# A mixture-of-experts layer in 32 runs of one batch and one expert, with the second product turned round

## The chip, the core and the metric

The kernel runs on one core of a Trainium2 chip. The metric is the time of the device in microseconds, a median over several executions. The engines are TensorE (PE: matmuls; its weight loads are PEld), VectorE (DVE), ScalarE (ACT), GpSimd (POOL) and SyncE (SP), which here only issues DMAs.

## The reference, cut to what matters

Two transformer layers on x of 2 batches x 2048 tokens x 256 channels, each with adaptive normalisation. Layer 0 is a linear attention and then the expert layer that the change is about:

```python
def _L0_ffn_ref(x, router_w, w1, b1, w2, b2):       # x: 2 x 2048 x 256, 8 experts, hidden 1024
    capacity = max(1, int(Sz * CAP_FACTOR / E) + 1) # 513
    scores = softmax(einsum('bsd,ed->bse', x, router_w), axis=-1)
    gate_vals, sel_idx = top_k(swapaxes(scores, 1, 2), capacity)   # each expert picks 513 tokens of each batch
    tokens = x[b_idx, sel_idx]
    h = gelu(einsum('becd,edh->bech', tokens, w1) + b1[None, :, None, :], approximate=False)
    y = einsum('bech,ehd->becd', h, w2) + b2[None, :, None, :]
    gated = y * gate_vals[..., None]
    return zeros_like(x).at[b_idx, sel_idx].add(gated)
```

The result times a row `gb` of its batch is added to x. Layer 1 follows (MLPs for q, k, v, a causal product, a normalisation, then a feed-forward of the best expert of each token); its arithmetic isn't changed.

## The kernel before

The program is written by engine: every engine has its own list of instructions, in the order in which the code issues them, and waits on semaphores by hand. There is no planner. The stages in the order of time are: layer 0's attention (to about 292 us), a search for each expert's threshold (15 rounds of a count on VectorE and a matmul), the lists of picked tokens, the first FFN, layer 1's attention, its lists, its feed-forward.

**Lists (lines 1101 to 1123, 539 to 545, 1646 to 1656).** Each picked token has a slot among the 1026 of its expert (513 of batch 0, then 513 of batch 1). A loop over the 32 tiles of 128 tokens builds one-hot matrices: VectorE compares the slot's low digit with 0 to 113 (`hot_lo`, 8 experts x 114) and its high digit with 0 to 8 (`hot_hi`), GpSimd multiplies `hot_hi` with five payloads (token number in two parts, gate in three bf16 parts: `hot_pay`), and TensorE sums eight matmuls into one bank. From that bank VectorE makes `slot_tok` (token numbers) and `slot_gate`, in the layout that the indirect DMAs of GpSimd want: one token number on each of 114 partitions. The payload of gates is made at lines 1003 to 1009, ahead of the search.

**First FFN (24 runs).** An expert's 1026 rows are three runs of 342, each of three blocks of 114 rows; the middle run holds rows of both batches, so `modulate_picked` (lines 1127 to 1141) and `gb_mix` cut it. For a run GpSimd gathers three blocks from `norm_dram` (line 557). TensorE turns them (`turn_picked`, line 1664), VectorE modulates and splits them in `pT_hi` and `pT_lo`, TensorE does the first product: for each of 8 parts m of the hidden size six matmuls with standing W1 (w_hi and w_lo) and 342 moving columns (line 1682), in four banks in turn. ScalarE applies Gelu twice (lines 719 and 723: rounded, and in full), VectorE subtracts (`hid_lo`, line 1182). In the second product (lines 1697 and 1702) the hidden rows stand, 114 columns of them, and W2 moves with 256 columns: 24 matmuls for each block, 72 a run, and y comes out with the rows on the partitions. VectorE adds b2 (line 1199), multiplies with gate and row (line 1205), and GpSimd adds the rows to `acc_dram` (line 571); before each new expert it waits until all earlier additions have landed.

**Weights.** SyncE loads an expert's W1 and W2 (1 MB each, one buffer `w_raw`) once the previous split is done (`w_lo_made`). ScalarE rounds them to `w_hi` in four pieces after the second run of an expert (line 701), VectorE makes `w_lo` in four pieces (line 1147) in the third run.

**Behind the FFN.** `next_layer_rows` and the statistics of x's first tiles stand on VectorE between the last blocks of the last run. x comes back from `acc_dram` in four parts (line 413); the first two wait for all but the last run's additions.

Of the kernel before, what the change touches and what calls it, by code (L numbers as in the profile page):

```python
# [13 lines left out]
def program(nc, d, out):  # L14

    f32, bf16, f16, f32r = mybir.dt.float32, mybir.dt.bfloat16, mybir.dt.float16, mybir.dt.float32r
    i32, u32 = mybir.dt.int32, mybir.dt.uint32
# [16 lines left out]
    RB = 114  # L34
    NB0 = B * CAP // RB
    JB = 3
    RN = JB * RB
    assert NB0 * RB == B * CAP
# [4 lines left out]
    with ctx:  # L43
# [7 lines left out]
        norm_dram = nc.dram_tensor("norm_dram", [B * N, C], f32).ap()  # L51
# [83 lines left out]
        b1_col = sb("b1_col", [P, E, M], on=l0f)  # L135
        b1_now = sb("b1_now", [P, 2, M], on=l0f)
        b2_row = sb("b2_row", [P, E, C], on=l0f)
        gb_mix = sb("gb_mix", [P, 3, C], on=l0f)
        gb_part = sb("gb_part", [P, C], on=l0f)
        slot_tok = sb("slot_tok", [P, E, NB0], u32, on=l0f)  # L140
        slot_gate = sb("slot_gate", [P, E, NB0], on=l0f)
        low_half = sb("low_half", [P, 2], on=l0f)

        l0s = ExitStack()
        probT = sb("probT", [P, B, P], on=l0s)
        above = sb("above", [P, B, P], on=l0s)
        equal = sb("equal", [P, B, P], on=l0s)
        rank = sb("rank", [P, B, P], on=l0s)
        slot = sb("slot", [P, B, P], on=l0s)
        hi_T = sb("hi_T", [P, B, P], on=l0s)  # L150
        count_out = sb("count_out", [P, 3, B, P], bf16, on=l0s)
        count = sb("count", [P, 3, B], bf16, on=l0s)
        need = sb("need", [P, B], on=l0s)
        ident_b = sb("ident_b", [P, E], on=l0s)
        same_e = sb("same_e", [P, P], bf16, on=l0s)
        before_e = sb("before_e", [P, P], bf16, on=l0s)
        digit_f = sb("digit_f", [P, 3, B], on=l0s)
        digit_i = sb("digit_i", [P, 3, B], i32, on=l0s)
        took = sb("took", [P, 3, B], i32, on=l0s)
        took_xor = sb("took_xor", [P, B], i32, on=l0s)  # L160
        floor_i = sb("floor_i", [P, B], i32, on=l0s)
        next_i = sb("next_i", [P, 3, B], i32, on=l0s)
        cand = sb("cand", [P, 3, B], i32, on=l0s)
        lo_tok = sb("lo_tok", [P, T, E], bf16, on=l0s)
        hi_tok = sb("hi_tok", [P, T, E], bf16, on=l0s)
        NP0 = 5
        pay = sb("pay", [P, T, E, NP0], bf16, on=l0s)
        gate_rest = sb("gate_rest", [P, T, E], on=l0s)
        iota_lo = sb("iota_lo", [P, P], bf16, on=l0s)
        iota_hi = sb("iota_hi", [P, 40], bf16, on=l0s)  # L170
        hot_lo = sb("hot_lo", [P, 4, E, RB], bf16, on=l0s)
        hot_hi = sb("hot_hi", [P, 4, E, NB0], bf16, on=l0s)
        hot_pay = sb("hot_pay", [P, 4, E, NB0, NP0], bf16, on=l0s)
        packed = sb("packed", [P, E, NB0, NP0], on=l0s)
        l0s.close()
        picked = sb("picked", [P, 2, JB, C], on=l0f)
# [4 lines left out]
        y_b2 = sb("y_b2", [P, 2, C], on=l0f)  # L181
        y_out = sb("y_out", [P, 2, JB, C], on=l0f)
        mag1 = sb("mag1", [P, B, 2, C], on=l0f)
# [28 lines left out]
        l1a = ExitStack()  # L212
        midT = sb("midT", [P, 3, K, GN], on=l1a)
        score = sb("score", [P, 2, P], on=l1a)
        xa = sb("xa", [P, GT, C], on=l1a)
        aT = sb("aT", [P, K, GN], on=l1a)
# [97 lines left out]
        RUNS = JB * E  # L314
        assert (JB - 1) * RN >= CAP
# [1613 lines left out]
```

## Time and profile before

| | |
|---|---|
| median of 3 executions | 1492.21 us (1492.04 to 1493.51) |
| the profiled execution: its time, its span | 1493.06, 1491.3 us |
| PE busy, clock granted in the mean | 87%, 0.917 |
| DVE, ACT, POOL busy | 60%, 36%, 30% |
| one run of the first FFN, 24 in all | 16.65 us |

The span is that from the first to the last instruction; the time of the execution has some more around it. Busy shares are means over stages that differ much, so the stages are read one by one, in windows. In the rows below a name before `<-` is the tile written, those behind it are read, numbers of buffers are left out; L1682 is line 1682 of the kernel before. TensorE's clock is given as a share of 2.4 GHz: 0.50 is 1.2 GHz.

### The profile page before, as it was taken

The numbers are of one execution on the slowest core, as the hardware profiler recorded it, in microseconds if no ns is written. First come the engines' busy times: TensorE is split into PE (matmuls) and PEld (weight loads), VectorE is DVE, ScalarE is ACT, GpSimd is POOL, SyncE is SP. The second block draws the span as 40 slices with busy tenths as digits, with TensorE's granted clock in tenths as the row PEclk, the third lists the DMA queues.
The fourth block names the chain that finished last, engine by engine and source line by source line (L and its number), as shares of the span: only waits on it lengthen the run. The fifth ranks groups of instructions, "written<-read, shape, count | busy, mean of one in ns | idle before, by whom it ended". The sixth has DMA issues, their size and how long they took to land.

```text
span 1491.3 us, 23453 instructions
## 1 busy us (share of the span) xinstructions
PE 1300.1 (87%) x7694; PEld 1086.4 (73%) x7695; DVE 901.7 (60%) x2516; ACT 543.7 (36%) x1054; POOL 448.2 (30%) x341
## 2 busy tenths in 40 slices
PE   7988898643569999999999899999995299999996
PEld 4566456522469999999999566666664189999996
DVE  4477456789957576657665427777768633333332
ACT  3322232210026554665455232222220155555552
POOL 1001000104855566656553201111101123333332
PEclk9999799865579999999999899999998599999998
DMA  6002000310033444344433710000000622212220
GB/s 236 1 1 93 21 1 29 126 45 0 0 97 57 85 101 98 50 92 99 100 50 74 268 79 29 29 29 28 28 29 27 253 71 33 33 32 35 36 34 10
DMA packets 81087, 94.63 MB, mean 63 GB/s; under 512 B 24608, under 2 KB 72240, under 8 KB 78720
## 3 DMA queue, kind: packets, MB, share of 16 engines
q1 hardware_dynamic: 43584, 67.50, 12.8%
q0 software_dynamic: 37440, 26.32, 11.2%
q8 instruction: 35, 0.57, 0.2%
q14 instruction: 28, 0.23, 0.0%
HBM read 64.24 MB, written 30.31 MB: 63 GB/s over the span
## 4 chain that ended last, share of the span: by engine, by line
PE 65%; issue 21%; DVE 10%; ACT 1%; DMA 1%; POOL 1%; DVEq 0%; POOLq 0%; ACTq 0%; SPq 0%
PE bank L1682 12%; PE bank L1865 9%; PE bank L1888 9%; PE bank L1697 9%; PE bank L1731 6%; PE bank L1702 4%; DVE hot_lo L1105 2%; PE bank L1820 2%; PE bank L1824 2%; PE bank L1740 2%; PE bank L1747 2%; PE bank L1735 2%; DVE count_out L1018 1%; PE bank L1664 1%; PE bank L1826 1%
## 5 line engine op out<-in xcount | busy, mean ns | idle before, releaser
L492 POOL TENSOR_TENSOR rstd<-var_eps,half 128x4 f32<-128x4 f32 x48 | 57.7, 1203 | 555.6 <-DVE var_eps L874 555.6
L719 ACT ACTIVATE hid_hi<-bank,b_now 128x342 fp32r<-128x342 f32 x192 | 105.4, 549 | 181.0 <-PE bank L1682 181.0
L571 POOL DMA_INDIRECT acc_dram<-y_out,slot_tok x72 | 148.2, 2058 | 72.0 <-DVE y_out L1205 50.1
L1182 DVE TENSOR_TENSOR hid_lo<-hid,hid_hi 128x342 fp32r<-128x342 f32 x192 | 97.9, 516 | 82.4 <-ACT hid L723 81.6
L1865 PE MATMUL bank<-oT,w_now 128*128 128x128 f32 x1248 | 147.3, 277 | 0.0
L1865 PEld LDWEIGHTS bank<-oT,w_now 128*128 128x128 f32 x1248 | 144.1, 194 | 0.1
L1888 PE MATMUL bank<-e_w,o_midT 128*128 x624 | 141.0, 379 | 0.0
L1697 PE MATMUL bank<-w_hi,hid_hi 128*114 128x256 f32 x576 | 140.4, 283 | 0.0
L1697 PE MATMUL bank<-w_lo,hid_hi 128*114 128x256 f32 x576 | 138.7, 280 | 0.0
L797 ACT ACTIVATE o_midT<-bank,o_b 128x128 f32<-128x128 f32 x312 | 85.0, 382 | 132.9 <-DVE o_b L1440 123.3
L1682 PE MATMUL bank<-pT_hi,w_hi 128*128 128x342 f32 x384 | 124.3, 324 | 2.9 <-DVE pT_lo L1140 2.9
L1888 PEld LDWEIGHTS bank<-e_w,o_midT 128*128 128x128 f32 x624 | 115.7, 190 | 14.1
L1682 PE MATMUL bank<-pT_lo,w_hi 128*128 128x342 f32 x384 | 124.0, 323 | 0.0
L1682 PE MATMUL bank<-pT_hi,w_lo 128*128 128x342 f32 x384 | 123.2, 321 | 0.0
L557 POOL DMA_INDIRECT picked<-norm_dram,slot_tok x72 | 87.0, 1209 | 111.6 <-PE bank L1664 92.2
L629 POOL DMA_INDIRECT y_dram<-o_out,slot_to x39 | 61.8, 1585 | 181.3 <-DVE o_out L1471 181.3
L723 ACT ACTIVATE hid<-bank,b_now 128x342 f32<-128x342 f32 x192 | 103.9, 541 | 0.4 <-DVE hid_lo L1182 0.4
L1697 PEld LDWEIGHTS bank<-w_hi,hid_hi 128*114 128x114 f32 x576 | 101.8, 177 | 0.0
L1697 PEld LDWEIGHTS bank<-w_lo,hid_hi 128*114 128x114 f32 x576 | 101.8, 177 | 0.0
L1463 DVE TENSOR_TENSOR o_y<-bank,o_b 128x256 f32<-128x256 f32 x39 | 16.6, 425 | 122.9 <-PE bank L1888 122.9
L1731 PE MATMUL bank<-aT,a_w 128*128 128x512 f32 x192 | 86.3, 607 | 2.2 <-ACT aT L754 2.2
L784 ACT ACTIVATE w_now<-e_w 128x2048 f32 x39 | 76.2, 1956 | 18.9 <-DVE id_sum L1423 18.6
(303 smaller groups left out, 2591.9 us busy)
## 6 DMA issues: line engine op xcount, KB each, us to landing
w_raw<-L_ffn_w_in SPq DMA_DIRECT2D x16, 1024.0 KB, 7.6
e_w<-ew_in SPq DMA_DIRECT2D x16, 1024.0 KB, 15.3
feat_dram<-feat_n SPq DMA_DIRECT2D x8, 514.0 KB, 3.5
norm_dram<-xn SPq DMA_DIRECT2D x8, 512.0 KB, 3.0
acc_dram<-X SPq DMA_DIRECT2D x8, 512.0 KB, 3.8
y_dram<-X SPq DMA_DIRECT2D x8, 512.0 KB, 2.9
X<-L_attn_x_in SPq DMA_DIRECT2D x1, 2048.0 KB, 17.6
X<-acc_dram SPq DMA_DIRECT2D x1, 2048.0 KB, 8.7
```

The lines of the kernel that those rows point to most:

```text
L557: nc.gpsimd.indirect_dma_start(out=picked[0:RB, q % 2, j], out_offset=None, in_=norm_dram, in_offset=bass.IndirectOffsetOnAxis(ap=slot_tok ...
L571: nc.gpsimd.indirect_dma_start(out=acc_dram, out_offset=bass.IndirectOffsetOnAxis(ap=slot_tok[0:RB, blk // NB0, blk % NB0:blk % NB0 + 1], ...
L719: nc.scalar.activation(hid_hi[:, m], bank[2 + m % 4][:, 0:RN], ACT.Gelu, bias=b1_now[:, v, m:m + 1]).then_inc(hid_hi_made, 1)
L723: nc.scalar.activation(hid[:, m % 4], bank[2 + m % 4][:, 0:RN], ACT.Gelu, bias=b1_now[:, v, m:m + 1]).then_inc(hid_made, 1)
L784: nc.scalar.activation(w1_now[:, u], e_w1[:, bass.ds(e, 1)].rearrange("p e k f -> p (e k) f"), ACT.Copy).then_inc(w1_copied, 1)
L797: nc.scalar.activation(o_midT[:, u, m], bank[1 + m // 2][:, (m % 2) * P:(m % 2 + 1) * P], ACT.Relu, bias=o_b1[:, u, m:m + 1]).then_inc(o_m ...
L1182: nc.vector.tensor_tensor(hid_lo[:, m], hid[:, m % 4], hid_hi[:, m].bitcast(f32), ALU.subtract).then_inc(hid_lo_made, 1)
L1682: last = nc.tensor.matmul(bank[2 + m % 4][:, 0:RN], w[:, v, 0, k * F + m * P:k * F + (m + 1) * P], p[:, s % 2, k], start=k == 0 and n == 0 ...
L1697: nc.tensor.matmul(to, hid_hi[:, m, j * RB:(j + 1) * RB], w[:, v, 1, m * C:(m + 1) * C], start=m == 0 and w is w_hi, stop=False)
L1731: last = nc.tensor.matmul(bank[2 + i % 2][:], a_w1[:, a, k, m * P:(m + 1) * P], aT[:, k], start=k == 0, stop=k == K - 1)
L1865: last = nc.tensor.matmul(bank[1 + m // 2][:, (m % 2) * P:(m % 2 + 1) * P], w1_now[:, u, k, m * P:(m + 1) * P], oT1[:, u, k], start=k == 0 ...
L1888: last = nc.tensor.matmul(bank[5 + u][:, 0:C], o_midT[:, u, m], e_w2[:, bass.ds(e, 1), m].rearrange("p e c -> p (e c)"), start=m == 0, sto ...
```

## The change

The 8 x 2 pairs of expert and batch become visits, batch 0 first, each of 2 runs of 258 rows, three blocks of 86. Rows behind the 513th of a pair are padding: their gather reads a row that exists, their addition is dropped by the bounds check. Each expert's weights are loaded, rounded and split twice.

```diff
-    RB = 114
-    NB0 = B * CAP // RB
-    JB = 3
+    RB, JB, RE = 86, 3, 2
     RN = JB * RB
+    RUNS = B * E * RE
+    VISITS = B * E
+    AC, CC = 32, 17
+    LIST = AC * CC
```

The lists hold token numbers only. The slot is cut in digits of 32 and 17; ScalarE multiplies the one-hot of the low digit with the token number; two tiles a step. The sums are copied out, stored to memory by SyncE and loaded again as rows of 86 slots; TensorE turns these to 86 partitions. Batch 0's list goes after ten of 16 steps. The gate is stored as columns 256 to 263 of `norm_dram` (two DMAs) and comes with each gathered row (`gate_f`).

```diff
+            def over_experts(hot_of, iota, n, of, step):
+                return nc.vector.tensor_tensor(hot_of[:, step % 2].rearrange("p t e h -> p (t e) h"),
...
+            def list_step(step):
+                if step >= 2:
+                    dve.wait_ge(packed_ready, step - 1)
+                    dve.wait_ge(ci_hot, TP * (step - 1))
+                over_experts(hot_c, iota_c, CC, lo_tok, step).then_inc(c_hot, 1)
+                over_experts(hot_a, iota_a, AC, hi_tok, step).then_inc(a_hot, 1)
...
+            for step in range(T // TP):
+                list_step(step)
+                if step == TB // TP + 1:
+                    list_packed(0)
+            list_ids(0, bank[0][0:RB, 0:E * RE * JB])
+            list_packed(1)
...
+            def number_rows(n):
...
+                for a in range(TP):
+                    nc.scalar.activation(hot_ci[:, n % 2, a], hot_c[:, n % 2, a], ACT.Identity, scale=id_col[:, TP * n + a:TP * n + a + 1]).then_inc(ci_hot, 1)
...
+            def turn_lists(b):
+                sp.wait_ge(packed_step, b + 1)
+                for k in range(4):
+                    sp.dma_start(list_to[b, k], packed[AC * k:AC * (k + 1), b, :, k]).then_inc(list_out, 16)
+                sp.wait_ge(list_out, 64 * (b + 1))
+                for e in range(E):
+                    sp.dma_start(ids[e * RE * JB:(e + 1) * RE * JB, b], list_from[b, e, 0:RE * RN].rearrange("(j p) -> j p", p=RB)).then_inc(list_in, 16)
```

In the second product W2 stands (128 x 128) and the hidden rows move, 258 columns; y comes out with its channels on the partitions. ScalarE adds b2 and copies it (`finish_y`), TensorE turns it back block by block while the next run's first product goes on (`turn_y`), VectorE multiplies with gate and row in one operation (`add_rows`). The first product has three banks instead of four.

```diff
+            def turn_y(q, u, j, to):
+                for c in range(K):
+                    last = nc.tensor.transpose(to[:, c * P:(c + 1) * P], yT[:, u, c, j * RB:(j + 1) * RB], ident[:])
+                last.then_inc(yt_ready, 1)
+            Y_BANK = [bank[5][0:RB, 0:C], bank[5][0:RB, C:2 * C], bank[5][0:RB, 0:C]]
...
+                        for m in range(M):
+                            if m >= 3:
+                                pe.wait_ge(hid_made, M * q + m - 2)
...
+                            if not (at and q == 0):
+                                for j in {2: (0, 1), 5: (2,)}.get(m, ()):
+                                    if j == 0:
+                                        pe.wait_ge(yT_made, K * q)
...
+                                    if not (at and q == 1 and j < 2):
+                                        pe.wait_ge(f_made, JB * (q - 1) + (0, 0, 2)[j])
+                                    turn_y(q - 1, (s + 1) % 2, j, Y_BANK[j])
...
+                        for m in range(M):
+                            pe.wait_ge(hid_hi_made, M * q + m + 1)
+                            for c in range(K):
+                                at_c = slice(m * C + c * P, m * C + (c + 1) * P)
                                 for w in (w_hi, w_lo):
+                                    nc.tensor.matmul(bank[6 + c][:, 0:RN], w[:, v, 1, at_c], hid_hi[:, m], start=m == 0 and w is w_hi, stop=False)
```

```diff
+            def add_rows(q, u, b, j, since, bank_of):
+                dve.wait_ge(yt_ready, JB * q + (2, 2, 3)[j])
+                if j == 0:
+                    dve.wait_ge(gate_copied, q + 1)
+                    wait(dve, scattered[u], 16 * JB * since)
+                nc.vector.scalar_tensor_tensor(y_out[0:RB, u, j], bank_of, gate_f[0:RB, u, j:j + 1], row[0:RB, 0, b, 3],
+                                               ALU.mult, ALU.mult).then_inc(f_made, 1)
...
+                            if not (at and q == 0):
+                                yb = (q - 1) // (RUNS // B) if at else b
+                                for j in {3: (0, 1), 5: (2,)}.get(m, ()):
+                                    add_rows(q - 1, (s + 1) % 2, yb, j, 2 * i + (s - 1) // 2, Y_BANK[j])
```

On ScalarE the rounding of the next weights stands after the first run of a visit. On VectorE the order in a run is: eight `hid_lo` with the `add_rows` of the run before between them, the modulation of the next run, two pieces of the weight split; `finish_rows(1)` stays behind the first run. GpSimd's gather waits for the whole modulation of the run whose buffer it takes. Of x, the first three parts are loaded back once batch 0's additions have landed; `next_layer_rows`, the statistics and the normalisation of the first tiles stand between the last `hid_lo` and the last run's `add_rows`.

## Rows read from the trace of the kernel before

**Rows 1.** The page: busy time by engine; the chain that ended last, shares by engine.

```profile
PE 1300.1 (87%) x7694; PEld 1086.4 (73%) x7695; DVE 901.7 (60%) x2516; ACT 543.7 (36%) x1054; POOL 448.2 (30%) x341
...
PE 65%; issue 21%; DVE 10%; ACT 1%; DMA 1%; POOL 1%; DVEq 0%; POOLq 0%; ACTq 0%; SPq 0%
```

**Rows 2.** Windows: busy us (count) of PE, PEld, DVE, ACT, POOL; clock, DMA share, GB/s.

```profile
355.00:412.00 57.00, 29.83 (x254) 26.82 (x254) 55.74 (x64) 0.00 (x0) 47.84 (x32) 0.50 0.00 0
...
612.36:812.20 199.84, 199.84 (x1516) 199.64 (x1514) 131.50 (x244) 102.61 (x204) 111.46 (x67) 1.00 0.39 81
```

**Rows 3.** Timeline, list stages of both layers: start, length, engine, line, operation [idle before].

```profile
386.75 1.10 DVE L1105 TENSOR_TENSOR hot_lo<-iota_lo,lo_tok 128x912 bf16<-128x912 bf16 x1
...
386.88 0.94 PE L1655 MATMUL bank<-hot_pay,hot_lo 128*114 128x45 bf16 x8 [0.82 <-POOL hot_pay L543]
...
1177.10 0.47 DVE L1407 TENSOR_TENSOR hot_id<-hot_block,tok_id 128x312 f16<-128x312 f16 x1
```

**Rows 4.** Chain that ended last, search to first run: start, length, what.

```profile
294.75 0.48 DVE pay L1003
...
296.91 0.51 DVE probT L1011
...
354.20 0.34 DVE lo_tok L1095
...
415.54 1.37 POOL picked L557
...
427.36 9.54 PE bank L1682 x48
```

**Rows 5.** The same chain in the first FFN, two neighbouring runs.

```profile
595.87 7.58 PE bank L1682 x48
...
604.04 1.90 PE bank L1697 x16
...
612.52 7.58 PE bank L1682 x48
```

**Rows 6.** Timeline of one run, from the end of its first hidden part.

```profile
613.15 0.32 PE L1682 MATMUL bank<-pT_hi,w_lo 128*128 128x342 f32 x1
...
613.51 0.55 ACT L719 ACTIVATE hid_hi<-bank,b_now 128x342 fp32r<-128x342 f32 x1 [5.25 <-PE bank L1682]
...
613.95 0.54 ACT L723 ACTIVATE hid<-bank,b_now 128x342 f32<-128x342 f32 x1
...
614.52 0.52 DVE L1182 TENSOR_TENSOR hid_lo<-hid,hid_hi 128x342 fp32r<-128x342 f32 x1 [0.91 <-ACT hid L723]
```

**Rows 7.** Timeline, single places of layer 1, and one issue of SyncE.

```profile
860.49 1.04 PE L1717 MATMUL bank<-ident,xa 128*128 128x128 f32 x8
...
1149.33 1.66 DVE L1223 SCALAR_TENSOR_TENSOR a_out<-bank,mean,l_row 128x256 f32<-128x256 f32 x4
...
430.36 0.41 SPq L392 DMA_DIRECT2D w_raw<-L_ffn_w_in  x1
```

**Rows 8.** Groups by line: count, busy us, mean ns of one, idle before.

```profile
L1147 DVE TENSOR_TENSOR w_lo<-w_raw,w_hi 128x1024 fp32r<-128x1024 f32 x32 | 38.3, 1220 | 0.7
...
L701 ACT ACTIVATE w_hi<-w_raw 128x1024 fp32r<-128x1024 f32 x32 | 31.2, 1060 | 0.0
```

**Rows 9.** DMA issues: count, KB each, mean us to landing.

```profile
w_raw<-L_ffn_w_in SPq DMA_DIRECT2D x2, 1024.0 KB, 9.6
...
c_sb<-cT_in SPq DMA_DIRECT2D x2, 2.0 KB, 1.7
```

**Rows 10.** The chain again, from the last run to layer 1's projection.

```profile
826.42 0.67 DVE l_row L1171 x2
...
830.57 1.06 POOL rstd L492
...
835.86 12.98 PE bank L1731 x24
```

**Rows 11.** Timeline, the last eight matmuls of the first FFN.

```profile
827.17 1.11 PE L1702 MATMUL bank<-w_hi,hid_lo 128*114 128x256 f32 x8
```

More of the change, by code:

```diff
@@ L134, in program @@
         w_lo = sb("w_lo", [P, 2, 2, K * F], f32r, on=l0f)
[L135 to L176, printed above, removed]
+        picked = sb("picked", [P, 2, JB, C + E], on=l0f)
         pT = sb("pT", [P, K, RN], on=l0f)
@@ new lines, in _, with finish_y @@
+            act.wait_ge(r_const, 3)
+            for n in range(T // TP):
+                number_rows(n)
+            def finish_y(q, v, u):
+                for c in range(K):
+                    act.wait_ge(f_ready, K * q + c + 1)
+                    if not (isinstance(q, int) and q < 2):
+                        act.wait_ge(yt_ready, JB * (q - 1))
+                    nc.scalar.activation(yT[:, u, c], bank[6 + c][:, 0:RN], ACT.Identity, bias=b_now[:, v, M + c:M + c + 1]).then_inc(yT_made, 1)
@@ L717, in expert_runs, with visits @@
+            def visits(i):
+                for v in range(2):
+                    x = 2 * i + v
+                    act.wait_ge(b1_made, x + 1)
+                    for r in range(RE):
+                        q, s = 4 * i + RE * v + r, RE * v + r
+                        if not (first_pair(i) and s == 0):
+                            finish_y(q - 1, v if r else 1 - v, (s + 1) % 2)
                         for m in range(M):
                             act.wait_ge(hid_ready, M * q + m + 1)
-                            nc.scalar.activation(hid_hi[:, m], bank[2 + m % 4][:, 0:RN], ACT.Gelu,
-                                                 bias=b1_now[:, v, m:m + 1]).then_inc(hid_hi_made, 1)
@@ L733, in _ @@
+            visits(0)
+            with act.Fori(1, VISITS // 2 - 1) as i:
+                visits(i)
+            visits(VISITS // 2 - 1)
+            finish_y(RUNS - 1, 1, 1)
             act.wait_ge(a_in, 16 * 11)
@@ new lines, in visits @@
+                        if at and q == 0:
+                            list_ids(1, bank[5][0:RB, 0:E * RE * JB])
+                        if r == 0 and not (at and x == VISITS - 1):
+                            next_bias((x + 1) % E if at else x + 1 - E * b, 1 - v)
+                        if not last:
+                            q1 = q + 1
+                            x1 = x + r
+                            modulate_picked(q1, (s + 1) % 2, x1 % E if at else x1 - E * b, x1 // E if at else b)
+                        if not (at and x == VISITS - 1):
+                            split_weights(x + 1, 1 - v, ((0, 1), (2, 3))[r])
@@ new lines, in visits @@
+                        if at and q == 0:
+                            finish_rows(1, mag1[:])
+            half_visits = VISITS // B // 2
+            visits(0, 0)
+            with dve.Fori(1, half_visits - 1) as i:
+                visits(i, 0)
+            visits(half_visits - 1, 0)
+            visits(half_visits, 1)
+            with dve.Fori(half_visits + 1, 2 * half_visits - 1) as i:
+                visits(i, 1)
+            visits(2 * half_visits - 1, 1)
+            next_layer_rows()
@@ L1218, in scaled_norm @@
+            dve.wait_ge(x_back[0], 16)
+            ln_stats(tiles_of(0), NL0)
+            ln_apply(tiles_of(0), xa_tiles, NL0)
+            for j in range(JB):
+                add_rows(RUNS - 1, 1, 1, j, RUNS // 2 - 1, (Y_BANK + [bank[4][0:RB, 0:C]])[j if j < 2 else 3])
             def scaled_norm(tile, tmp, b, scale, add, to, n, k, *before):
@@ new lines, in visits @@
+                        for m in range(M):
+                            pe.wait_ge(hid_lo_made, M * q + m + 1)
+                            for c in range(K):
+                                last = nc.tensor.matmul(bank[6 + c][:, 0:RN], w_hi[:, v, 1, m * C + c * P:m * C + (c + 1) * P], hid_lo[:, m], start=False, stop=m == M - 1)
+                                if m == M - 1:
+                                    last.then_inc(f_ready, 1)
+            visits(0)
+            with pe.Fori(1, VISITS // 2 - 1) as i:
+                visits(i)
@@ L1756, in _ @@
             turn_x(NL0)
+            pe.wait_ge(yT_made, K * RUNS)
+            pe.wait_ge(f_made, JB * (RUNS - 1))
+            for j in range(JB):
+                turn_y(RUNS - 1, 1, j, Y_BANK[j] if j < 2 else bank[4][0:RB, 0:C])
             pe.wait_ge(a_in, 16 * 11)
```

418 lines of the change are left out of this document (193 added, 225 removed).

## The prediction

> **What bounds the kernel now.** I read first the busy times of the engines and the chain that ended last [rows 1]: TensorE works 87% of the span and carries most of the chain. The windows by stage [rows 2] then show two very different stages where the change falls. In the list stage (355 to 412 us) TensorE is on the lower clock, no DMA moves, and VectorE and GpSimd alternate. In the first FFN (12 runs in 612.36:812.20) TensorE is busy all of the 199.84 us, at clock 1.00, and VectorE and ScalarE are busy 66% and 51%. So what the change takes from the list stage counts in full, and in the FFN each TensorE instruction counts in full, while other engines cost something only where TensorE comes to wait for them.
>
> The FFN's pace stands in the chain [rows 5]: a run starts at 595.87 and the next at 612.52, 16.65 us. Of it 48 matmuls of 342 columns take 7.58 (158 ns each), 16 of 256 columns 1.90 (118 to 119 ns each; 72 of them are 8.5), and what is left, about 0.55, is six transposes (93 ns each).
>
> **The list stage, removed and added.** The loop over 32 token tiles ended at about 412 after its start behind lo_tok at 354.54 [rows 3, 4]; the first gather started at 415.54, 61.0 us after the loop began. One tile takes 57/32 = 1.76 to 1.78 us, in a ring of hot_hi, hot_pay on GpSimd and eight matmuls (0.94 us) [rows 3]. Four products for `pay` ahead of the search go too: 294.75 to 296.91, 2.1 us on the chain [rows 4].
> The new loop has 16 steps. On VectorE each has comparisons of 272 and of 512 elements (16 expert columns times 17 and 32). The rows at 912 elements (1.10 us) and 312 (0.47) [rows 3] give 1.04 ns an element: 0.43 and 0.68, less about 0.08 by which neighbours overlap, 0.95 to 1.1 a step. ScalarE's two products of 136 elements and four matmuls (0.5 by the eight in 0.94) close a ring over two steps, about 1.9 long, so it fits into two steps too. I take 1.03 a step, 16.5 us. Ends: 0.95 x 16 = 15.2; if the ring takes as long as the present one, 28.
> The list of batch 0 is copied out after ten steps, at 10.3 + 0.4 = 10.7 us. SyncE issues four stores (0.41 and a gap each [rows 7]); the last starts at 12.1. A small transfer landed in 1.7 us [rows 9]; these go to memory in 68-byte pieces, so 1.7 to 3 each: landed at 13.9. Eight loads then start every 0.47 us, the last at 17.2, landed at 19.0. A transpose, its drain and three VectorE operations on 48 elements: 1.4. The first gather starts at 20.4 instead of 61.0. Gain 40.6, with `pay` 42.7; the conversion for the first run has 258 columns instead of 342, 0.4 less: **43.1 us**, so the first product starts at 427.36 - 43.1 = 384.3. Ends: 34 (slow loop or slow round trip) and 46. The trip for batch 1 lies beside the first gathers and the first product of run 0. The stores of the gates (two, beside layer work) and the later load of expert 0 are covered by the search (296.91 to 354.20 [rows 4]).
>
> **The FFN's matmuls.** There are 32 runs of 96 matmuls of 258 columns, 792,576 columns, against 24 runs with 48 x 342 + 72 x 256 = 836,352. Moving columns take 342/2.4 = 142.5 and 256/2.4 = 106.7 ns at the upper clock; the rows show 158 and 118, in both cases 1.107 times that. By this ratio 258 columns take 119.0 ns, and 96 take 11.43 us. The other reading is a fixed 15.4 ns for a 128-column stationary load (the old second product had one of 114 columns): 107.5 + 15.4 = 122.9 ns, 11.80 us. I take 119, since one ratio explains both rows.
> By the Trainium skill ("TensorE: Matmul & The Clock Gate", section "Back-to-back issue gap") the isolated gap is N/2.4 + 2.5 ns, and in a stream of loads and matmuls both operations set the spacing. The first half would give 145 ns at 342 columns and 110 at 258, 0.9 us less a run; the trace's 158 disagrees with it, and the second half of the rule is the reading with 122.9, a rival below.
> Transposes of the gathered rows: six of 86 columns, 0.43 by columns, 0.56 if the 128-column load sets them; 0.50. New: six transposes of yT, moving 128 columns; eight such took 1.04 us from the first start to the last end, 0.109 us apart [rows 7]: 0.65. Together a run is 11.43 + 0.50 + 0.65 = 12.58 us without waits. 32 x 12.58 = 402.6 against 24 x 16.65 = 399.6. So the standing W2 saves 20 us of columns, and the transposes back (32 x 0.65 = 21 us) spend it: by TensorE alone a draw.
>
> **The new wait in each run.** Take a run's first matmul as 0, six matmuls of one m are 0.714 us. From the last matmul's slot (613.31, one 0.158 slot after 613.15) to ScalarE's start at 613.51 is 0.20; hid_hi to hid is 0.44 apart; hid lasts 0.54 and VectorE starts 0.03 behind it [rows 6]. For 258 columns I take 0.36 apart, 0.47 long and 0.43 for hid_lo (ends: the 342-column values, and their 258/342). m = 2 ends at 2.14; four yT transposes (finish_y was done by about 1.0) end at 2.58; m = 3 ends at 3.29; its hid_hi starts at 3.49, hid at 3.85, ends at 4.33; hid_lo 4.36 to 4.77; then the two add_rows, 0.415 apart by four such from a bank in 1.66 us and 0.485 long [rows 7]: done at 5.65. TensorE has finished m = 5 at 4.72 and must wait for both before it turns the third block, because that block goes to the bank just read: it restarts at 5.70, a stall of **0.98 us** (ends 0.6 and 1.5). Behind the waiting transposes stand m = 6 and 7, then the transposes of the next run (needed by VectorE only at about 9) and the second product. m = 7 ends at 7.35, the picked transposes at 7.85, the second product at 13.57. With three banks instead of four, m waits for hid of m - 3, ready 0.3 us before it is needed: free, with little in hand.
> VectorE: its busy time was 10.96 us a run [rows 2] with a third of four splits of 1.22 [rows 8]; now two of the four splits fall in every run (2.44), 258 columns scale the rest down to about 7.5, and it ends its run at about 13.8, 1.6 us before the next hid_lo is due. ScalarE: 16 Gelus at 0.36 to 0.44, two for yT, and four weight copies of 1.06 [rows 8] every second run: 9 to 12 of 13.57. GpSimd: 111.46 us for 67 issues, 1.66 each; six a run are 10.
>
> **Weight loads, twice as many.** Visit x + 2 is loaded after w_lo of x + 1, at 0.2 us into visit x + 1; the pair landed 9.6 us after issue in this stage [rows 9], so at 10.3. ScalarE wants it after its last Gelu at 8.5, waits, and ends its copies (4 x 0.97) at 14.2, 0.6 late for the next finish_y. The yT transposes' gap absorbs half: 0.25 us x 15 visits, 4 us. Before, the copy came one and a half runs after its load and was free.
>
> **Ends of the FFN.** Run 0 meets the lower clock: 9.54 for its 48 matmuls [rows 4], not 7.58, so 11.43 + 0.50 + 1.96 = 13.9 without yT. finish_rows (four operations on 512 elements and two on 1024, which a split of 1024 bounds at 1.22 [rows 8]; I take 0.69 and 0.82) stays after run 0 on VectorE, 4.4 us, now in a 13.6 us run behind list_ids and two splits: hid_lo starts 3.7 late in run 1 and the wait there grows by 2.3. Sum: 13.9 + 31 x 13.57 + 2.3 + 4 = 440.9 us; end at 384.3 + 440.9 = 825.2, before 827.17 + 8 x 0.118 = 828.1 [rows 11]: 2.9 earlier.
> The tail: before, next_layer_rows started at 826.42, the reciprocal root at 830.57 and the projection at 835.86 [rows 10], 7.8 after the last matmul. Now batch 0's rows are back early, and that chain starts once hid_lo of the last run is done, 9.0 into the run; 4.15 later comes the root, 5.3 later the projection: 18.4, which is 4.8 after the last matmul. Gain 3.0. The last y's transposes fit in between.
>
> **Sum.** -2.9 - 3.0 = -5.9 us. Against the profiled execution (1493.06 with a span of 1491.3) that is 1487.2; it lies 0.85 above the median of the runs, 1492.21, so I say 1486.3 for the median. The change pays for 31 stalls (30 us) and late weights with what the lists give.
>
> **Rivals.** A. The 128-column load adds a fixed 15.4 ns: 32 x 0.37 = 11.8 us more, 1498, slower than before. For it: the stationary operand of the second product grows from 114 to 128 columns and 342 columns show just that difference. Against: the ratio 1.107 in both. It decides from 121 ns on (5.9 us over 3072 matmuls is 1.9 ns each).
> B. The stall at the third yT block is not there or half as long (ScalarE and VectorE shorter than scaled): 15 to 30 us less, 1457 to 1471. For it: ends above; against: six steps in series, each from a row.
> C. The lists' way through memory or the slower ring: 7 to 10 us of the gain gone, 1495.
> D. Weights land later than 10 us after issue, or VectorE falls behind: every further us costs about 15 us, or the stall is 1.5: 1502 to 1520. For it: three transfers now meet in a shorter run. Against: scatters start only at 5.4 us of a run, so the load meets fewer of them.
>
> **Chances.** Forecast (1481 to 1491.5) 0.42; A 0.18; B 0.15; C 0.10; D 0.15. Range: 1464 to 1508 leaves out half of B's far end and of D's. The likeliest case's own range is 1481 to 1491. Faster by over 0.2% (3 us, what a measurement here can tell from none): 0.40 of the forecast, B, a little of C, 0.57. Within: 0.11. Slower: A, D and the rest, 0.32.
>
> **What would show it.** First product near 384; the first gather near 375; list steps of 1.03 us. Runs of 13.6 us with one idle stretch of TensorE of about 1 us before every third yT block, released by y_out; matmuls 119 ns apart (122.9: A). ScalarE's weight copies waiting for the load and ending 0.6 into the next run. The projection 4.8 us after the last FFN matmul. Wrong, if the idle stretch stands elsewhere, or runs take over 13.8 us.

## The result and the profile after

The changed kernel takes 1521.05 us (median of 4 runs, 1515.64 to 1525.3) against 1492.48 for the kernel before on the same chip (1492.04 to 1493.51): 1.0188 times the time, 95% interval 1.015 to 1.0227. It is slower by 1.9%, where 1486.3 was predicted; 1521 also lies outside the range. The profiled execution took 1525.3 us with a span of 1523.6.

The page of the changed kernel: busy times, packets, and the chain by engine, to be read against [rows 1].

```profile
PE 1303.7 (86%) x7938; PEld 1081.4 (71%) x7939; DVE 888.0 (58%) x2583; ACT 625.4 (41%) x1310; POOL 565.4 (37%) x352
...
DMA packets 152464, 111.39 MB, mean 73 GB/s; under 512 B 85921, under 2 KB 141745, under 8 KB 150225
...
PE 50%; issue 24%; DVE 10%; DMA 8%; ACT 5%; POOL 1%; SPq 0%; POOLq 0%; DVEq 0%; ACTq 0%
...
L572 POOL DMA_INDIRECT acc_dram<-y_out,put_tok x96 | 249.2, 2596 | 72.9 <-issue 32.3
...
L562 POOL DMA_INDIRECT picked<-norm_dram,pick_tok x96 | 152.7, 1590 | 113.3 <-issue 101.6
```

TensorE's busy time is the same to 4 us, as forecast. What is new: DMA and ScalarE are on the chain (8% and 5%), and GpSimd is 117 us busier. Its issues are not only more numerous (96 and 96 against 72 and 72): a gather costs 1590 ns of GpSimd and an addition 2596, where the kernel before paid 1209 and 2058 (rows at the end of this section).

**The list stage** does what it should. The chain of the changed kernel (start, length, what):

```profile
361.28 0.68 DVE hot_a L1117
361.97 0.22 DVE packed L1131
...
363.52 1.80 DMA list_dram<-packed
...
367.69 1.33 DMA ids<-list_dram
...
371.12 2.94 POOL picked L562
...
376.12 5.12 DMA picked<-norm_dram,pick_tok
...
381.37 1.11 PE bank L1699 x6
```

List steps stand 0.95 us apart, the first gather is at 371.12, and the first product started at 384.91 instead of 427.36 [rows 4]: 42.4 us earlier. Note the 5.12 us that the last of three gathers took to land.

**A run.** The starts of the first product of each run in TensorE's timeline are 31 distances. Run 0 took 14.22 us and the fifteen even runs after it 13.60 to 13.63; the fifteen odd ones took 15.45 to 18.41, 45.3 us over 13.6 in all. One wait of TensorE in run 6 and one in run 7 (timeline):

```profile
483.16 0.42 PE L1705 MATMUL bank<-ident,yT 128*86 128x128 f32 x2 [0.74 <-DVE y_out L1197]
494.79 0.63 PE L1705 MATMUL bank<-ident,yT 128*86 128x128 f32 x4 [1.39 <-ACT yT L731]
```

The chain of waits ahead of the second of them, and ScalarE's timeline:

```profile
477.65 0.37 SPq L389
...
478.12 11.89 DMA w_raw<-L_ffn_w_in
```

```profile
490.03 3.90 ACT L702 ACTIVATE w_hi<-w_raw 128x1024 fp32r<-128x1024 f32 x4 [4.12 <-DMA w_raw<-L_ffn_w_in]
493.84 0.82 ACT L731 ACTIVATE yT<-bank,b_now 128x258 f32<-128x258 f32 x2
```

The first row is the stall that was forecast, 0.74 us of idle TensorE ahead of a third block of y. The second is a new one: the second half of the weights lands 11.9 us after its issue, ScalarE stands 4.12 us in front of it, its copies end at 493.9, and only then comes yT, for which TensorE waits. Not all of the 45.3 us is waiting. Two odd runs in windows (busy us of PE, PEld, DVE, ACT, POOL; then clock, DMA share, GB/s):

```profile
549.50:566.49 16.99, 14.59 (x111) 14.12 (x110) 11.53 (x20) 10.80 (x22) 13.53 (x8) 0.90 0.29 36
610.56:626.87 16.31, 13.32 (x110) 12.65 (x109) 11.40 (x20) 10.11 (x22) 13.91 (x7) 1.00 0.30 38
```

In the first of them TensorE stood still for 2.38 us before the yT transposes at 554.18; from 555.32 to 558.54 its products then started 0.215 us apart instead of 0.12, the pace of 1.2 GHz. Seven of the fifteen odd runs had a granted clock of 0.81 to 0.91 like this one, and TensorE was busy in them for 14.6 to 15.6 us where the others have 13.3: about 10 of the 45.3 us.

Over the FFN ScalarE's wait for the weights is the third longest, and the additions and gathers take long to land. Waits in 385:866 (us in total, times, longest), then DMA issues in 385:840 (count, KB, us to landing):

```profile
ACT w_hi L702 <- DMA w_raw<-L_ffn_w_in: 69.5, 15, 5.6
...
PE bank L1705 <- ACT yT L731: 28.3, 15, 2.8
```

```profile
w_raw<-L_ffn_w_in SPq DMA_DIRECT2D x30, 1024.0 KB, 9.5
picked<-norm_dram,pick_tok POOLq DMA_INDIRECT x90, 5.8
acc_dram<-y_out,put_tok POOLq DMA_INDIRECT x87, 8.2
```

No wait of TensorE for a gather stands among the waits of this stretch. GpSimd's groups (count, busy us, mean ns) and the DMA issues of the kernel before in 385:820; [rows 9] had only one pair of these loads:

```profile
L571 POOL DMA_INDIRECT acc_dram<-y_out,slot_tok x69 | 142.4, 2064 | 62.9 <-DVE y_out L1205 41.3 <-issue 19.8 <-DMA acc_dram<-y_out,slot_tok 1.8
L557 POOL DMA_INDIRECT picked<-norm_dram,slot_tok x72 | 87.0, 1209 | 111.6 <-PE bank L1664 92.2 <-issue 15.2 <-DVE y_b L1123 4.1
```

```profile
w_raw<-L_ffn_w_in SPq DMA_DIRECT2D x14, 1024.0 KB, 7.6
picked<-norm_dram,slot_tok POOLq DMA_INDIRECT x72, 3.7
acc_dram<-y_out,slot_tok POOLq DMA_INDIRECT x69, 5.5
```

These landing times are medians over a group, and a weight load is issued in two halves. The second halves by themselves, first the kernel before (L392), then the changed one (L390):

```profile
DMA to landing us min/median/max: 7.2/11.3/12.0
DMA to landing us min/median/max: 7.2/12.0/13.4
```

**The end of the FFN.** The last product ended at 865.6, 9.2 us ahead of the projection. Chain of the changed kernel:

```profile
850.55 9.67 DMA acc_dram<-y_out,put_tok
...
866.72 2.45 POOL acc_dram L572
...
869.87 1.04 POOL rstd L509
...
871.40 2.30 PE bank L1767 x8
```

The reciprocal root stands in GpSimd's queue behind run 30's additions, which waited for the landing of run 29's. The account against the kernel before: first product 42.4 us earlier, last FFN product 37.5 later (865.6 against 828.1), projection 38.9 later (874.8 against 835.9 [rows 10]), end of the span 32.3 later. So behind the projection 6.6 us came back, for which no step of the prediction stood; about 3.5 of them lie in stretches that the kernel before ran at a lower granted clock (windows 835.86:860.00 at 0.90 before against 874.80:899.00 at 0.97 after, and 1035.00:1060.00 at 0.93 before).

### The profile page after: what moved, and what is told of

It reads as the page before. It is cut to its first block, busy times and chain, and to the rows that moved or that the text cites. A ratio compares the mean times of both kernels' runs of the same rounds, so it can differ in the third digit from the quotient of the medians.

```text
span 1523.6 us, 24609 instructions
## 1 busy us (share of the span) xinstructions
PE 1303.7 (86%) x7938; PEld 1081.4 (71%) x7939; DVE 888.0 (58%) x2583; ACT 625.4 (41%) x1310; POOL 565.4 (37%) x352
## 2 busy tenths in 40 slices
DMA packets 152464, 111.39 MB, mean 73 GB/s; under 512 B 85921, under 2 KB 141745, under 8 KB 150225
## 3 DMA queue, kind: packets, MB, share of 16 engines
q0 software_dynamic: 93504, 27.17, 12.8%
## 4 chain that ended last, share of the span: by engine, by line
PE 50%; issue 24%; DVE 10%; DMA 8%; ACT 5%; POOL 1%; SPq 0%; POOLq 0%; DVEq 0%; ACTq 0%
PE bank L1919 9%; PE bank L1942 9%; DMA w_raw<-L_ffn_w_in 6%; PE bank L1781 5%; PE bank L1727 5%; PE bank L1750 4%; PE bank L1874 2%; PE bank L1754 2%; PE bank L1790 2%; PE bank L1797 2%; PE bank L1785 2%; PE bank L1878 2%; DVE count_out L1035 1%; ACT w_hi L702 1%; PE bank L1705 1%
## 5 line engine op out<-in xcount | busy, mean ns | idle before, releaser
L572 POOL DMA_INDIRECT acc_dram<-y_out,put_tok x96 | 249.2, 2596 | 72.9 <-issue 32.3
L562 POOL DMA_INDIRECT picked<-norm_dram,pick_tok x96 | 152.7, 1590 | 113.3 <-issue 101.6
L1212 DVE TENSOR_TENSOR hid_lo<-hid,hid_hi 128x258 fp32r<-128x258 f32 x256 | 107.3, 428 | 136.6 <-ACT hid L747 136.0
L1727 PE MATMUL bank<-pT_hi,w_hi 128*128 128x258 f32 x512 | 156.6, 306 | 2.9 <-DVE pT_lo L1162 2.4
L1727 PE MATMUL bank<-pT_lo,w_hi 128*128 128x258 f32 x512 | 149.7, 292 | 0.0
L1727 PE MATMUL bank<-pT_hi,w_lo 128*128 128x258 f32 x512 | 149.7, 292 | 0.0
L743 ACT ACTIVATE hid_hi<-bank,b_now 128x258 fp32r<-128x258 f32 x256 | 125.0, 488 | 39.0 <-PE bank L1727 38.9
L1750 PE MATMUL bank<-hid_hi,w_hi 128*128 128x258 f32 x512 | 126.7, 289 | 0.0
L747 ACT ACTIVATE hid<-bank,b_now 128x258 f32<-128x258 f32 x256 | 125.4, 490 | 0.4 <-DVE hid_lo L1212 0.4
L1750 PE MATMUL bank<-hid_hi,w_lo 128*128 128x258 f32 x512 | 124.0, 282 | 0.0
```

Of the source, the lines that this page charges most:

```text
L562: nc.gpsimd.indirect_dma_start(out=picked[0:RB, q % 2, j], out_offset=None, in_=norm_dram, in_offset=rows_at(pick_tok, q, j)).then_inc(gat ...
L572: nc.gpsimd.indirect_dma_start(out=acc_dram, out_offset=rows_at(put_tok, q, j), in_=y_out[0:RB, q % 2, j], in_offset=None, bounds_check=B ...
L743: nc.scalar.activation(hid_hi[:, m], bank[2 + m % 3][:, 0:RN], ACT.Gelu, bias=b_now[:, v, m:m + 1]).then_inc(hid_hi_made, 1)
L747: nc.scalar.activation(hid[:, m % 4], bank[2 + m % 3][:, 0:RN], ACT.Gelu, bias=b_now[:, v, m:m + 1]).then_inc(hid_made, 1)
L1212: nc.vector.tensor_tensor(hid_lo[:, m], hid[:, m % 4], hid_hi[:, m].bitcast(f32), ALU.subtract).then_inc(hid_lo_made, 1)
L1727: last = nc.tensor.matmul(bank[2 + m % 3][:, 0:RN], w[:, v, 0, k * F + m * P:k * F + (m + 1) * P], p[:, s % 2, k], start=k == 0 and n == 0 ...
```

## The experiments

All times are medians of 4 runs or more beside runs of the kernel before on the same chip. The changed kernel was measured in a series of its own and spread over 10 us (1515.64 to 1525.3), so a difference of a few us to it says little. The first four asked about the late weights; the prediction's own term for them was 4 us.

**e1: loads without bytes.** After the first expert only 16 of 1024 columns of W1 and 4 of 256 of W2 are loaded.

> Of each expert's weights after the first only 16 columns of W1 and 4 of W2 are loaded (the rest of the buffer keeps expert 0's values); rounding and splitting stay. Theory (the odd runs wait because the second weight load lands 12 us after its issue, and ScalarE stands in front of it with finish_y behind): the odd runs fall from 15.4 to 18.4 us to 13.6, but for run 1, which keeps finish_rows (about 16); total 35 to 42 us less than the changed kernel, about 1482. Rival 1 (ScalarE's four copies and VectorE's two splits in each visit are too much work, whatever the load): odd runs stay above 15 us and the total within 8 us of the changed kernel.

Measured 1512.70 us, 1.0113 (1.0095 to 1.0131) of the kernel before: 8 us less than the change, not 39. The distances of its runs tell why: from run 2 to run 10 they are 13.54 to 13.65, without any odd excess, and then 14.42, 14.49, 17.19, 17.05... TensorE's waits in run 11 (timeline):

```profile
545.34 0.42 PE L1709 MATMUL bank<-ident,yT 128*86 128x128 f32 x2 [1.06 <-DVE y_out L1201]
547.52 0.67 PE L1703 MATMUL bank<-ident,picked 86*128 86x86 f32 x6 [0.32 <-DMA picked<-norm_dram,pick_tok]
```

The gathered rows are late. GpSimd has no reserve left: three gathers and three additions with 0.30 between any two are 3 x (1.59 + 2.60 + 0.60) = 14.4 us a run, more than the 13.6 that TensorE needs. The two runs by which the gathers are ahead cover the difference at first. So behind the loads stood a second bound.

**e2, e3, e4: order on ScalarE and TensorE.** e2 puts ScalarE's rounding and VectorE's splits behind a visit's second run; e3 turns the third y block after m = 7; e4 does both.

```
e2: if r == 0 and not (... VISITS - 1): round_weights   ->  if r == 1 ...
    split_weights(x + 1, 1 - v, ((0, 1), (2, 3))[r])    ->  ((), (0, 1, 2, 3))[r]
e3: {2: (0, 1), 5: (2,)} and {3: (0, 1), 5: (2,)}       ->  7: (2,)
```

> Rounding of the next weights and all four pieces of their split stand after the second run of a visit instead of the first; all loads in full. Theory: the load now has a run and a half, so ScalarE never waits for it; VectorE ends its second run 2.5 us later, which costs a few tenths a visit at the next first product; 32 to 40 us less than the changed kernel, 1481 to 1490. Rival 1 (too much work in front of finish_y): the work is only moved, total within 8 us of the changed kernel.

> The third block of y is turned and added after m = 7 instead of m = 5, the rest as in the changed kernel. Theory: the wait of 0.74 us idle (about 1.0 us a run) at the third block goes in the even runs (13.6 to 12.6), but the ring load, rounding, split, next load keeps its length, so odd runs get longer by most of what the even ones save: 3 to 15 us less. Rival 2 (the stalls add up independently): 31 us less, 1490. Rival 3 (GpSimd's issues, 13.5 us a run, are the bound): nothing.

> Both edits: rounding and splits after the second run, third block after m = 7. Theory with no other bound: runs of 12.6 us, 60 to 70 us less than the changed kernel, 1451 to 1461. Rival 3 (GpSimd issues 3 gathers of 1.43 + 0.3 and 3 additions of 2.46 + 0.3 us a run, 13.5 us): runs stay near 13.5 and the total is near that of the kernel with the first edit alone, 1480 to 1488.

e2: 1506.53 us (1.0075, 1.0058 to 1.0092). ScalarE's wait for the weights is gone (69.5 us to none), and the time falls by 14.5, not by the 32 to 40 expected. e3: 1518.45 (1.0169, 1.0136 to 1.0202): the undisturbed runs take 12.68 instead of 13.60, so the stall was worth 0.92 us a run, but most of the others grow, to 14 to 21. e4: 1503.31 (1.0070, 1.0049 to 1.0091), above both its theory (1451 to 1461) and its rival (1480 to 1488). Its TensorE at its best makes a run in 12.72 us, yet the FFN from first to last product takes 456 us, 14.2 a run, and that is GpSimd's price: 3 x (1.60 + 2.54 + 0.60) = 14.2. From GpSimd's timeline of e4, one run and the next gather; below, TensorE's wait for that run's gathers:

```profile
575.25 2.35 POOL L562 DMA_INDIRECT picked<-norm_dram,pick_tok  x1 [0.30 <-DVE pT_lo L1162]
...
580.15 1.43 POOL L562 DMA_INDIRECT picked<-norm_dram,pick_tok  x1 [0.30 <-issue]
...
585.13 2.57 POOL L572 DMA_INDIRECT acc_dram<-y_out,put_tok  x1 [0.30 <-issue]
588.00 2.43 POOL L572 DMA_INDIRECT acc_dram<-y_out,put_tok  x1 [0.30 <-issue]
590.74 1.48 POOL L562 DMA_INDIRECT picked<-norm_dram,pick_tok  x1 [0.30 <-issue]
```

```profile
589.20 1.04 PE L1699 MATMUL bank<-ident,picked 86*128 86x86 f32 x6 [4.96 <-DMA picked<-norm_dram,pick_tok]
```

Nearly every issue follows the one before with 0.30 between: 15.5 us for this run's six, and the engine does not rest. The theory that the late weights alone explain the miss had fallen; the question was now why an issue is so dear.

**e6, e8: blocks of 88 rows.** One number is changed: `RB, JB, RE = 86, 3, 2` becomes `88, 3, 2`, so a run has 264 columns. e6 is the changed kernel with that edit alone, e8 is e4 with it.

> The changed kernel with blocks of 88 rows instead of 86 (264 columns a run, RB = 88), nothing else. Theory: with e1 and e4 at hand, GpSimd is the second bound of the runs: an issue is 1.59 us (gather) or 2.6 us (addition) plus 0.3, 14.3 us a run, where the kernel before with 114 rows paid 1.21 and 2.06; and it is 86 rows that make it dear, since they divide badly over the DMA engines (716 packets an addition). With 88 rows the issues fall to those of before or lower (11.6 us a run), the additions land in 5 us instead of 7 to 13. TensorE's even runs grow by 6 columns in 258 (13.6 to 13.9 us). The waits for the weights stay, so the time falls little: 1505 to 1520 against 1521 of the changed kernel. Rival: the dearer issue comes from something else (the check of bounds in the addition, VectorE's work beside it); then issues stay at 1.59 and 2.6 and the time is 1525 to 1535, by the longer products.

> Kernel e4 (rounding of the weights and the third block of y late) with blocks of 88 rows. In e4 the runs that GpSimd didn't hold took 12.7 us; with 264 columns that is 13.0, and 3 x (1.21 + 2.06 + 0.6) = 11.6 us of issues lie beside it. Theory (86 rows are what makes the issues dear): 32 runs of 13.1 us from 385 us, the last product at 805, the projection 5 us behind: 1460 to 1470 us, faster than the kernel before. Rival (issues stay at 14.3 us a run): 1503 to 1512.

e6: **1476.34 us** (0.9896, 0.9879 to 0.9912), 45 us less than the change and 16 less than the kernel before; both theories had put it above 1500. e8: **1456.61** (0.9753, 0.9737 to 0.9769), below its expected 1460 to 1470. GpSimd's groups, the DMA issues, and ScalarE's copies of the weights in e6, 385:815:

```profile
L572 POOL DMA_INDIRECT acc_dram<-y_out,put_tok x91 | 148.6, 1633 | 150.3 <-DVE y_out L1197 132.0 <-issue 18.3
L562 POOL DMA_INDIRECT picked<-norm_dram,pick_tok x87 | 99.3, 1141 | 34.3 <-issue 26.2 <-DVE pT_lo L1162 8.1
```

```profile
w_raw<-L_ffn_w_in SPq DMA_DIRECT2D x28, 1024.0 KB, 7.3
acc_dram<-y_out,put_tok POOLq DMA_INDIRECT x91, 3.8
picked<-norm_dram,pick_tok POOLq DMA_INDIRECT x87, 3.3
```

```profile
L702 ACT ACTIVATE w_hi<-w_raw 128x1024 fp32r<-128x1024 f32 x60 | 58.6, 1048 | 11.1 <-DMA w_raw<-L_ffn_w_in 11.1
```

An addition of 88 rows costs 1633 ns where 86 cost 2602, and lands in 3.8 us instead of 8.2; a gather 1141 instead of 1584, landing in 3.3 instead of 5.8. And here is what the expectation of e6 had missed: the weights land in 7.3 us instead of 9.5, ScalarE's wait shrinks from 69.5 to 11.1 us in all, and from run 2 on even and odd runs take 13.78 to 13.83 and 13.73 to 13.80. So with 88 rows the late weights go as well, without any edit to their loading. The page counts 25920 packets in GpSimd's queue, against 93504 in the changed kernel. The last product's end to the projection is 4.3 us, and the first product starts at 379.36, 5.5 us earlier, as the first gathers take less time (2.80 instead of 5.12 us for the last).

**e9, e15: additions of 16 rows.** The number of additions stays, 70 of each block's 86 rows are left out; on e4 (e9) and on the changed kernel (e15).

> Kernel e4, but each addition into the accumulator in memory takes 16 rows of its block of 86 (the other 70 are left out); their number stays at 96, the gathers stay whole. Theory (GpSimd's issues and the landing of the additions bound e4): the additions get cheap in GpSimd and land early, TensorE's own pace of 12.7 to 12.9 us a run shows in all 32 runs, the last product ends at 797 us, the time is 1450 to 1462. If an issue costs the same whatever it moves (a fixed price): GpSimd stays at 14.2 us a run and the time at 1500. Rival (what is left of the weights' loads, or the gathers, bounds): 1480 to 1500.

> The changed kernel with additions of 16 rows in place of 86 (the other 70 left out), nothing else; gathers whole. Asks whether the additions are behind the late weights too. Theory A (the packets of the additions on few DMA engines hold up the loads): odd runs without a wait for the weights, 13.6 to 13.8 us, last product near 820, the time 1470 to 1478. Theory B (the loads are late by themselves, as the second of a pair was in the kernel before): odd runs still 15 to 16 us, 1495 to 1512.

e9: 1454.37 us (0.9750, 0.9732 to 0.9767), as the theory had it: from run 2 on even runs take 12.72 to 12.79 us and odd ones 12.94 to 13.19. e15: 1487.35 (0.9956, 0.9940 to 0.9971), between the two theories. From run 3 on its odd runs take 13.7 to 14.4 us; the weights land in 9.0 us and ScalarE still waits 37.6 in all. So the additions account for about half of that wait (69.5 to 37.6). The gathers, still of 86 rows and landing in 5.8 us, may account for most of what is left, as with 88 rows in both it was 11.1; no run changes the gathers alone.

**e10: without the gate columns.** On e4; rows of 1024 instead of 1056 bytes, the gate taken from a channel of the row.

> Kernel e4 with the eight gate columns left out of the stored rows: a row is 1024 bytes instead of 1056, the gather takes 256 columns and the gate is read from a channel of the row (so the gates differ from the reference's). Gather and its packets: 3 a row before (258 packets for 86 rows), 2 or fewer then. If GpSimd's price goes by packets, the gather falls from 1.59 to about 1.25 us, 96 of them 33 us, and the time to 1475 (GpSimd at 13.2 us a run). If it goes by the number of rows and how they spread over the DMA engines, the gather stays at 1.59 and the time at 1500 to 1504.

1505.89 us (1.0089, 1.0072 to 1.0106), a gather 1578 ns, and the same 93504 packets in GpSimd's queue. The eight columns cost nothing, and the packet count of a gather, which was to change, did not; so this run does not test a price by packets.

**e12: late y without late rounding, 88 rows.**

> Blocks of 88 rows (e6) and the third block of y after m = 7 (e3); the rounding of the weights stays where the change has it. In e6 no odd run waited for weights any more (13.73 against 13.82 us), and each run held one stall for y of 0.73 us. Theory (with 88 rows only TensorE and that stall are left): 32 runs of 12.95 to 13.2 us, the time is 1455 to 1462, as e8 or a little less. Rival (the weights' wait comes back once the runs are shorter): odd runs over 14 us, 1465 to 1476.

1456.66 us (0.9758, 0.9742 to 0.9775), as e8. Its runs take 12.81 to 13.36 us, but for the first and run 29 (14.33): with punctual loads the place of the rounding does not matter, and only e3's edit pays. Its window 390:780 has TensorE busy for 388.90 of 390.00 us at clock 1.00, as [rows 2] had it.

**e13, e14: what it is about 86.** A run's list starts 257 places behind the one before and 258 columns are multiplied. e13 gathers 88, 88, 88 rows and adds 88, 88, 81; e14 gathers 87, 87, 87 and adds 87, 87, 83. Both have e4's order.

```
RN, RS = 258, 257;  NB = (88, 88, 82);  NP = (88, 88, 81)    # rows turned, rows added
for r, j: ids[r * JB + j:E * RE * JB:RE * JB, b] <- list_from[b, :, r * RS + j * RB:r * RS + (j + 1) * RB]
```

> Kernel e8 with products of 258 columns in place of 264: a run's list starts 257 places behind the one before, its blocks are gathered as 88, 88 and 88 rows, multiplied as 88, 88 and 82, and added as 88, 88 and 81. The lists are read back by 6 transfers a batch in place of 8. TensorE: e9 has shown 12.73 and 13.1 us for such runs beside cheap additions, against 12.95 and 13.4 in e8: 32 x 0.27 = 9 us less, 1447 to 1453. What it tells of the blocks: the odd 81 = 9 x 9. If an issue's price goes by the number of DMA engines, the largest divisor of the rows up to 16 (81: 9; 88: 11; 86: 2), an addition of 81 rows stays near 1.6 us. If only multiples of 8 or even numbers of rows are cheap, it costs 2.4 us or more (32 x 0.8 us more on GpSimd, which has that time), and lands as late as with 86.

> As e13, with blocks of 87, 87 and 84: gathers of 87 rows (3 x 29), additions of 87, 87 and 83 (prime). By the theory of the divisor an issue over 3 engines or 1 is as dear as one of 86 rows over 2, or dearer: gathers 1.4 us or more, additions of 87 rows 2.2 to 2.6, of 83 rows 2.6 or more with landings above 10 us; GpSimd bounds the runs again, and the time is 1500 to 1540. Rival (the number 86 itself was unlucky, the rows' spread doesn't matter): as e13, 1447 to 1455.

e13: **1454.03 us** (0.9740, 0.9724 to 0.9756), the best median with the whole computation, though its interval overlaps e8's and e12's and it lies just above its expected 1447 to 1453. e14: 1559.40 (1.0439, 1.0420 to 1.0457), 105 us slower by one row in each block, and slower than its expected 1500 to 1540. GpSimd's timelines: of e13 the last three additions (88, 88, 81 rows); of e14 a gather of 87 rows and additions of 87, 87 and 83; and then VectorE's of e14:

```profile
790.65 1.58 POOL L575 DMA_INDIRECT acc_dram<-y_out,put_tok  x1 [6.79 <-DVE y_out L1200]
792.53 1.61 POOL L575 DMA_INDIRECT acc_dram<-y_out,put_tok  x1 [0.30 <-issue]
794.45 1.57 POOL L575 DMA_INDIRECT acc_dram<-y_out,put_tok  x1 [0.30 <-issue]
```

```profile
620.81 1.27 POOL L565 DMA_INDIRECT picked<-norm_dram,pick_tok  x1 [0.30 <-issue]
622.38 2.12 POOL L575 DMA_INDIRECT acc_dram<-y_out,put_tok  x1 [0.30 <-issue]
624.80 2.10 POOL L575 DMA_INDIRECT acc_dram<-y_out,put_tok  x1 [0.30 <-issue]
627.21 3.55 POOL L575 DMA_INDIRECT acc_dram<-y_out,put_tok  x1 [0.30 <-issue]
```

```profile
626.87 0.87 DVE L1200 SCALAR_TENSOR_TENSOR y_out<-bank,gate_f,row 87x256 f32<-87x256 f32 x2 [6.04 <-DMA acc_dram<-y_out,put_tok]
```

The odd 81 is as cheap as 88, so neither evenness nor multiples of 8 decide. The undisturbed price of an addition over all kernels: 83 rows (a prime) 3.5 us, 86 (2 x 43) 2.43, 87 (3 x 29) 2.10, 114 (6 x 19, the kernel before) 1.84, 88 (8 x 11) and 81 (9 x 9) 1.57. It falls as the largest divisor up to 16 grows from 1 to 2, 3, 6, and is the same at 11 and 9. The Trainium skill ("DMA: Bandwidth & Descriptors", section "Why a DMA increments its semaphore by 16 and not by 1") has a transfer spread over the largest number of DMA engines, up to 16, that divides its outer dimension; for blocks of 86 rows that would be 2 engines, for 88 rows 11. Prices, landings and e13 beside e14 agree with that, though no view here shows the engines one by one. The DMA share of windows in which only the end of such an addition is in flight points the same way (e14, 83 rows; then the changed kernel, 86 rows; the share is the last figure but one):

```profile
891.00:895.00 4.00, 4.00 (x28) 4.00 (x28) 3.50 (x17) 0.00 (x0) 0.00 (x0) 0.77 0.08 12
858.00:859.50 1.50, 1.32 (x11) 1.33 (x12) 1.20 (x4) 0.49 (x2) 0.00 (x0) 1.00 0.15 25
```

A share of 0.08 of 16 engines is little more than one engine, 0.15 is a little over two, and the bytes per second (12 and 25 GB/s) stand in the same ratio. e14 is also held in a new place, the last line: VectorE waits 6.04 us for an addition to land before it may write y_out again, in every second run from run 7 on, and those runs take 18.6 to 21.3 us.

## Why the prediction was wrong, by its own steps

The profiled execution took 38.1 us more than the 1487.2 of the sum: first product 0.6 later than said, the FFN 480.7 us for 440.9 (+39.8), the tail 9.2 for 4.8 (+4.4), behind the projection -6.6.

**Right.** The list stage: first gather at 371 (375 said, 372.8 by the prediction's own sum), steps of 0.95 us (1.03), first product at 384.9 (384.3; the gathers' slow landing took back what the faster steps gave). The run: 13.60 us by 13.57, with one stall ahead of each third y block, released by y_out; it is 0.74 us of idle time and 0.92 a run by e3, for 0.98. The tail: 4.8 us was said, 4.3 to 5.0 are seen once the additions are cheap (e6, e8, e9, e12); in the change it was 9.2. With 88 rows the whole sum holds: e6's FFN took 442.4 us (379.4 to 821.8) with 264 columns, where 440.9 was said for 258.

**A step that failed: "GpSimd: 111.46 us for 67 issues, 1.66 each; six a run are 10."** It carried the price of issues over 114 rows to 86 rows as if it hung on nothing, gave it no second end, and left the 0.30 between two issues out. Measured: 14.4 us a run, over the 13.6 of TensorE. That is 32 x 0.8 = 26 us; e1, which has no late weights, shows it: its FFN ran from 385.7 to 852.5, 26 us longer than 440.9, and its tail took 13.8 instead of 4.8. In the changed kernel itself this bound lies hidden: its runs take 15.0 us in the mean, more than GpSimd's 14.4, and TensorE has no wait for a gather in it. There, as far as its waits show, GpSimd's issues and their landing cost time only in the tail (+4.4).

**The step that cost the time: the late weights, "0.25 us x 15 visits, 4 us".** The fifteen odd runs were over 13.6 us by 45.3 in all, where 4 and 2.3 for finish_rows stood in the sum. Two errors in it. 9.6 us in [rows 9] is the middle of a pair, whose halves landed 7.3 and 11.8 us after their issue in the kernel before (the pair issued at 631.16); the copies need both. This error alone is nearly enough: a second half issued 0.6 us into the visit and landed 11.8 later puts the end of the copies at 12.4 + 4 x 0.97 = 16.3 instead of 14.2, some 2.7 us late in each of 15 visits; the odd runs were 3.0 over in the mean, about 10 of the 45.3 us at the lower clock, for which the sum had no term. And rival D's "the load meets fewer of them" judged the additions by their number and not by how long each is in flight: 8.2 us to land instead of 5.5. e6 shows that the rows matter: with 88 of them, and as many additions, the second halves land in 8.6 us and the excess is gone. Against blocks of 114 rows, with 11.3, the 12.0 of 86 rows are only a little worse. Rival D named the place, with 1502 to 1520 and a chance of 0.15, but not the reason, nor that GpSimd stood beside it. The two bounds overlap: taking away either left most of the loss (e1 -8, e2 -14.5 us), both at once, by 88 rows, 45 (e6).

**Small: the matmul.** In the second product of the changed kernel matmuls of 258 columns start 120.0 ns apart (47 in 5.64 us, 485.46 to 491.10), in e6 those of 264 columns 121.9. The forecast's ratio (119.0) was off by 1, rival A's fixed load (122.9) by 3. A run without the stall takes 12.68 us (e3) for the 12.58 of the sum, 3 us in 32 runs. It did not show, as the stall was 0.06 shorter than said: that 13.60 met 13.57 so closely is in part luck.

**What is settled and what is not.** Shown: the price of an issue on GpSimd hangs on the rows of a block (e6, e13, e14), and with 88 rows instead of 86 both that price and the excess of the odd runs go (e6, e12). Argued only: that it is the number of DMA engines that does it, and how such transfers hold up a load of 1 MB. Not followed: about 3 of the 6.6 us behind the projection. Not tried: the kernel before with blocks that divide better than 114, so it stays open how much of its 1492 us is of the same kind.

## What to carry to other kernels

When a change alters the number of rows of an indirect transfer, price it anew, with two ends, both in the issuing engine and in landing time, and look at what the row count divides by: here 86 rows instead of 88 cost 45 us, 3% of the time. Take the landing of a group of transfers by its last one, not by the middle of the group: here that reading alone hid some 2 us a visit. And where two waits have one cause, removing either proves little: ask first what both share.

## What the runs showed of the hardware

- The price of an indirect transfer is not monotone in its rows: 81 rows 1.57 us of GpSimd, 83 rows 3.5, 86 rows 2.43, 88 rows 1.57, 114 rows 1.84.
- Packets follow it: three additions of 86 rows made 2148 packets (844.5:861 of the changed kernel), three of 88 rows 432 (798:813.5 of e6).
- Indirect transfers in flight go with slower large direct ones: loads of 1 MB landed in 9.5 us in the median beside blocks of 86 rows and in 7.3 beside 88 (second halves 12.0 and 8.6), although the whole kernel moved 111.39 MB in the one case and 110.95 in the other.
- The granted clock was 0.97 in 390:850 of the changed kernel, where TensorE was busy 409.76 of 460.00 us, and 1.00 in e6 (390:800) and e12 (390:780). In the changed kernel it was 1.00 in every even run behind the first and 0.81 to 0.91 in seven odd ones; in run 11 the products at half pace followed a stand of 2.38 us.
